# Slot tables of both expert stages: one-hot matrices built and scaled by one VectorE instruction per 128 tokens

## The diff under test

The GpSimd multiply and the ScalarE scaling are gone, with the tile `eqa` and their semaphores. VectorE writes both halves of `oha` itself, with `tensor_scalar`, which compares `iota` with a column of `cola` and multiplies by a second per-partition value; `ohb` is also made one tile of 128 tokens at a time. `part_id` becomes bf16.

```diff
-            eqa = [rb(f"eqa{i}", [P, TPH, P], BF16) for i in range(NOH)]
...
-                for n in range(NH):
-                    pool.wait_ge(matched, n + 1)
-                    tiles = slice(n % (NH // 2) * TPH, (n % (NH // 2) + 1) * TPH)
-                    nc.gpsimd.tensor_tensor(oha[n % NOH][:, :, 0, :], eqa[n % NOH][:],
-                                            c["tile_id"][:, tiles].unsqueeze(2).to_broadcast([P, TPH, P]),
-                                            ALU.mult).then_inc(hot_tile, 1)
...
-                for n in range(NH):
-                    act.wait_ge(matched, n + 1)
-                    nc.scalar.activation(oha[n % NOH][:, :, 1, :], eqa[n % NOH][:], ACT.Copy,
-                                         scale=c["part_id"][:]).then_inc(hot_part, 1)
...
-                hot_shape = [P, TPH, P]
-                iota = c["iota"][:].unsqueeze(1).to_broadcast(hot_shape)
                 for n in range(NH):
                     i, s = n // (NH // 2), n % NOH
-                    tiles = slice(n % (NH // 2) * TPH, (n % (NH // 2) + 1) * TPH)
-                    over_cols = lambda a: a[:, tiles].unsqueeze(2).to_broadcast(hot_shape)
                     if n >= NOH:
                         dve.wait_ge(placed, n - NOH + 1)
-                    nc.vector.tensor_tensor(eqa[s][:], iota, over_cols(cola[i]), ALU.is_equal).then_inc(matched, 1)
-                    nc.vector.tensor_tensor(ohb[s][:], iota, over_cols(colb[i]), ALU.is_equal).then_inc(hot, 1)
+                    for j in range(TPH):
+                        t = n % (NH // 2) * TPH + j
+                        at_a, at_b = cola[i][:, t:t + 1], colb[i][:, t:t + 1]
+                        nc.vector.tensor_scalar(oha[s][:, j, 0, :], c["iota"][:], at_a, c["tile_id"][:, t:t + 1],
+                                                ALU.is_equal, ALU.mult)
+                        nc.vector.tensor_scalar(oha[s][:, j, 1, :], c["iota"][:], at_a, c["part_id"][:],
+                                                ALU.is_equal, ALU.mult)
+                        last = nc.vector.tensor_scalar(ohb[s][:, j, :], c["iota"][:], at_b, None, ALU.is_equal)
+                    last.then_inc(hot, 1)
...
                 for n in range(NH):
                     pe.wait_ge(hot, n + 1)
-                    pe.wait_ge(hot_part, n + 1)
-                    pe.wait_ge(hot_tile, n + 1)
...
-            "part_id": sb("part_id", [P, 1]),
+            "part_id": sb("part_id", [P, 1], BF16),
```

More of the change, by code:

```diff
@@ L405, in moe @@
             topped, gate_chain, z_ready, gates_ready = (rs(n) for n in ("topped", "gate_chain", "z_ready", "gates_ready"))
-            matched, hot, hot_part, hot_tile, placed = (rs(n) for n in ("matched", "hot", "hot_part", "hot_tile", "placed"))
+            hot, placed = rs("hot"), rs("placed")
             next_raw = [rb(f"next_raw{n}", [P, KD, D]) for n in range(len(w_next))]
@@ L1352, in macaron @@
             "ident": sb("ident", [P, P]), "causal": sb("causal", [P, P]), "before": sb("before", [P, P], BF16),
-            "ones": sb("ones", [P, P], BF16), "iota": sb("iota", [P, P], BF16), "tile_id": sb("tile_id", [P, NT], BF16), "part_id": sb("part_id", [P, 1]),
+            "ones": sb("ones", [P, P], BF16), "iota": sb("iota", [P, P], BF16), "tile_id": sb("tile_id", [P, NT], BF16), "part_id": sb("part_id", [P, 1], BF16),
             "dummy_row": sb("dummy_row", [P, NCOL]), "rank": sb("rank", [P, E]),
```

## The computation

```python
idx1, idx2 = top two experts of each token by tokens @ wg          # E = 8
loc1 = jnp.cumsum(mask1, axis=0) - mask1
loc2 = jnp.cumsum(mask2, axis=0) - mask2 + jnp.sum(mask1, axis=0, keepdims=True)
f1 = idx1 * C + jnp.minimum(loc1_s, C - 1)                         # C = 2048 slots an expert
f2 = idx2 * C + jnp.minimum(loc2_s, C - 1)
disp = disp.at[f1].add(tokens * keep1[:, None])
disp = disp.at[f2].add(tokens * keep2[:, None])
h = jax.nn.gelu(jnp.einsum('ecd,edf->ecf', disp, w_gate), approximate=False)
eo = jnp.einsum('ecf,efd->ecd', h, w_down)
```

## Where the time went without the edit

| | before |
|---|---|
| time, median of 3 | 2500.87 us (2500.48 to 2501.19) |
| span of the profiled execution | 2500.2 us |
| mean granted TensorE clock | 0.932 |
| TensorE busy | 2204.4 us (88%) |
| VectorE busy | 1572.0 us (63%) |
| GpSimd busy | 1262.3 us (50%) |
| ScalarE busy | 796.8 us (32%) |

### One profiled run, no edit

One profiled execution on the slowest core, in us unless ns is written; L12 is line 12 of the kernel. 1 busy time (PEld: TensorE's weight loads), 2 busy tenths in 40 slices (PEclk: granted clock), 3 DMA queues, 4 the chain that ended last, 5 costly groups with the idle time before them and its releaser, 6 DMA issues. The chain is left out here.

```text
span 2500.2 us, 42766 instructions
## 1 busy us (share of the span) xinstructions
PE 2204.4 (88%) x15549; PEld 1902.0 (76%) x15549; DVE 1572.0 (63%) x3191; ACT 796.8 (32%) x1516; POOL 1262.3 (50%) x1183
## 2 busy tenths in 40 slices
PE   4248999999999994899999999725999999999997
PEld 3127999999999993777777777514999999999996
DVE  7884656656656654667767766695555555555554
ACT  3222323323323322333333333322233233233232
POOL 4565666666666664333433333364444444544444
PEclk8558999999999996999999999856999999999998
DMA  4462323323323322222322322321233233233333
GB/s 135 54 191 52 79 44 79 80 45 79 79 45 80 78 44 53 68 64 65 81 70 61 79 72 61 94 2 60 41 78 77 48 78 76 49 78 76 48 78 42
DMA packets 154529, 172.73 MB, mean 69 GB/s; under 512 B 40928, under 2 KB 134368, under 8 KB 154336
## 3 DMA queue, kind: packets, MB, share of 16 engines
q0 software_dynamic: 61760, 97.21, 20.9%
q1 hardware_dynamic: 92736, 75.10, 11.6%
HBM read 103.73 MB, written 62.20 MB: 66 GB/s over the span
## 5 line engine op out<-in xcount | busy, mean ns | idle before, releaser
L709 DVE CAST f_gh<-f_gelu 128x512 fp32r<-128x512 f32 x514 | 242.4, 472 | 614.3 <-ACT f_gelu L668 610.1
L668 ACT ACTIVATE f_gelu<-f_ps_up 128x512 f32<-128x512 f32 x514 | 307.7, 599 | 974.2 <-PE f_ps_up L71 974.2
L69 PE MATMUL f_ps_out<-f_wdh,f_gh 128*128 128x256 f32 x2048 | 576.1, 281 | 0.2 <-DVE f_gl L64 0.2
L71 PE MATMUL f_ps_out<-f_wdl,f_gh 128*128 128x256 f32 x2048 | 574.2, 280 | 0.0
L70 PE MATMUL f_ps_out<-f_wdh,f_gl 128*128 128x256 f32 x2048 | 572.7, 280 | 0.0
L69 PE MATMUL f_ps_up<-f_xh,f_wgh 128*128 128x512 f32 x1028 | 414.2, 403 | 5.7 <-DVE f_xl L64 5.7
L71 PE MATMUL f_ps_up<-f_xl,f_wgh 128*128 128x512 f32 x1028 | 408.3, 397 | 0.0
L70 PE MATMUL f_ps_up<-f_xh,f_wgl 128*128 128x512 f32 x1028 | 407.6, 396 | 0.0
L69 PEld LDWEIGHTS f_ps_out<-f_wdh,f_gh 128*128 128x128 f32 x2048 | 384.6, 188 | 28.7 <-DVE f_gl L64 6.5
L70 PEld LDWEIGHTS f_ps_out<-f_wdh,f_gl 128*128 128x128 f32 x2048 | 385.1, 188 | 23.3
L71 PEld LDWEIGHTS f_ps_out<-f_wdl,f_gh 128*128 128x128 f32 x2048 | 385.9, 188 | 0.0
(11 more groups left out here) (235 smaller groups left out, 3667.5 us busy)
## 6 DMA issues: line engine op xcount, KB each, us to landing
f_wg_raw<-in_w_gate SPq DMA_DIRECT2D x18, 1024.0 KB, 4.9
f_wd_raw<-in_w_down SPq DMA_DIRECT2D x18, 1024.0 KB, 8.6
a_qd<-a_q SPq DMA_DIRECT2D x512, 32.0 KB, 2.0
a_xb<-after_moe POOLq DMA_DIRECT2D x18, 512.0 KB, 4.6
out_rows<-a_x POOLq DMA_DIRECT2D x17, 512.0 KB, 5.1
dispatch_rows<-a_xn POOLq DMA_DIRECT2D x17, 512.0 KB, 3.8
r_x<-in_x SPq DMA_DIRECT2D x8, 1024.0 KB, 6.9
f_xg<-in_x,f_idx_row POOLq DMA_INDIRECT x136, 2.8
```

Source lines behind the costliest of these rows:

```text
L69: nc.tensor.matmul(out, ah, bh, start=first, stop=False)
L71: return nc.tensor.matmul(out, ah, bl, start=False, stop=final)
L668: nc.scalar.activation(g[s][:], ps_up[s][:], ACT.Gelu).then_inc(g_ready, 1)
L709: nc.vector.tensor_copy(gh[s][:], g[s][:]).then_inc(gh_ready, 1)
```

## Timing with the edit

The kernel now needs 1.2% more time.

The changed kernel took 2530.60 us (median of 4, 2529.59 to 2531.67) against 2501.03 us for the kernel before in the same comparison: 29.6 us more, ratio 1.0117 with a 95% interval of 1.0102 to 1.0131.

The account below looks back on a forecast made before the run. VectorE and GpSimd together were taken to bound the step; 24 instructions of 0.190 us a group made it some 75.1 us against 65.65, 9.4 us more in each of two stages, 19 in all: 2519 us, range 2455 to 2526.

Parts of the forecast that it names:

- VectorE and GpSimd together bound the step before: Expert stage, first comparison to copy of the finished table: these two engines bind it, 65.65 us for 16 groups.
- Nothing else of the stage fills the stretch: Same stretch: TensorE's eight matmuls take 1.86 of about 3.98 us a group; expert GEMMs can't start before the table.
- An instruction with two per-partition scalars costs 133 ns of stream: New 128-element VectorE instructions: single-rate stream 133 ns plus about 57 ns fixed, 190 ns each, an estimate.
- The 324 ns behind it: Spacing of the kernel's own 128x256 two-scalar instructions, split into 267 ns of stream and about 57 ns fixed.
- All 24 instructions of a group cost the same: VectorE, each group: 24 x 0.190 = 4.56 us against 3.98 before; 16 groups take 73.0 us.
- the 75.1 foreseen: Step time in us for each stage: 73.0 for 16 groups, plus last matmuls and hand-overs, against 65.65.
- 19 us more forecast: Whole kernel: 9.4 us more for each of the two stages, giving 2519 us.
- If the pointer forms in bf16 stream four per cycle: Faster rival: about 90 ns each, step about 37 us; stages gain 16 and 29 us, about 2455 us.
- The 45% put on a faster rate: Chance that bf16 pointer forms stream four per cycle (about 2455 us) or two (124 ns, about 2469 us).
- An instruction with immediates, 128 float32 elements in 0.23 us: 128x128 VectorE instruction with immediates: below the 0.28 us of single rate, so it looks like double rate.

## Review

### Why the prediction named the right side and too small a loss

The main cause of the measured loss: each of the 128-element instructions that were put on VectorE costs mostly a fixed time, of which about 0.06 us for every pointer scalar (a per-partition value that it reads). A group of 8 tiles needs 16 instructions of 0.22 us with two pointers and 8 of 0.17 us with one, 4.88 us, against 3.97 us for the group before. Over 16 groups and two stages that is 29 us; the kernel went from 2501.03 to 2530.60 us. Series of four equal instructions, set ahead of the loop, showed the parts: from start to start 0.10, 0.16 and 0.23 us with no, one and two pointers at 128 bf16 elements. By them 24 instructions without pointers are 2.4 us and 40 pointers another 2.4 us. Taking one of the two pointers from a third of the instructions, with the comparison and the multiply kept, brought the time down to 2513.60 us.

Point by point:

- VectorE and GpSimd together bound the step before: right. The wide comparison that took 2.91 us beside GpSimd's multiply took 1.22 us once the multiply was on VectorE too, as one instruction over 1024 elements, and the kernel took 2484.15 us against 2500.44 although VectorE had more to do.
- Nothing else of the stage fills the stretch, and the cost falls in full on the end: right. Both steps grew by 14.3 us, 28.6 of 29.6 us, and the copy of the start values, done by 165 us, played no part.
- An instruction with two per-partition scalars costs 133 ns of stream at one element per cycle of 1.04 ns and 57 ns of fixed cost, 190 ns: this step failed, and it is the term that put the time outside the range. The 324 ns behind it were measured at one width, 256 float32 elements, and split on the assumption of one element per cycle. At two widths they split otherwise: float32 runs two elements per cycle (0.26 us at 128, 0.46 us at 512), so the same 324 ns are 133 of stream and about 190 fixed. In bf16 the stream is four per cycle, 33 ns at 128, so one costs 0.22 us, not 0.19. The wrong split came near the true price by luck, because two errors of opposite sign nearly cancel at 128 elements: 100 ns too much of stream, 133 too little fixed.
- All 24 instructions of a group cost the same: wrong, and it hid part of the miss. The eight with one pointer cost 0.17 us, under the 0.19 assumed; the mean is 0.203 us. In all 384 instructions a stage, 13 ns each make the 5 us by which the step's 79.97 us exceeded the 75.1 foreseen, 10 us in two stages: 19 us more forecast, 29.6 measured.
- If the pointer forms in bf16 stream four per cycle, one costs about 90 ns and the kernel takes about 2455 us: the condition came true and the conclusion did not, since it carried over the 57 ns of fixed cost. An instruction of immediates alone does cost 0.10 us; two pointers bring it to 0.23. The 45% put on a faster rate stood on the same bad split.
- An instruction with immediates, 128 float32 elements in 0.23 us, beats the 0.28 us of single rate, so it looks like double rate while the pointer forms run at single: half right. Both run at double rate in float32; with two pointers the same size lasts 0.34 us, and the difference is the pointers.

That a loss was forecast at all is therefore in part luck: with the right rate and the wrong fixed cost the same sum gives a gain, 2455 us.

The division of labour does not lose the time. With GpSimd and ScalarE both out, but two comparisons and two multiplies over 1024 elements on VectorE, the kernel took 2495.84 us against 2501.61 for the kernel before, ratio 0.9977 (0.9967 to 0.9986). Nor do 24 pieces alone: at 0.10 us each they would be 2.4 us a group, under the 3.97 of before (an estimate from the series; no run has it, as the values compared differ by partition and need a pointer). It is the pieces with their 40 pointers.

### What to carry to other kernels

Before a duration is scaled to another width, measure it at two widths: one row gives only the sum of stream and fixed cost, and any split of it can look plausible. When wide instructions are cut into many of 128 elements, count instructions and pointer scalars, not elements: here 24 instructions with 40 pointers cost 4.88 us where four wide ones cost 3.80. When work is taken from a slow engine, ask also whether that engine holds up the fast one: taking GpSimd alone out of the step, with one wide multiply a group on VectorE in its place, gave 16 us (2484.15 against 2500.44).

### What the runs showed of the hardware

- A pointer scalar costs a VectorE `tensor_scalar` about 0.06 us an instruction, at 128 as at 1024 elements (0.10, 0.16 and 0.23 us with none, one and two at 128; 0.34, 0.40 and 0.46 at 1024).
- A pointer scalar doesn't lower the rate on SBUF operands: 0.26 ns an element in bf16 with none, one and two; 0.52 ns in float32 with two, as with immediates alone (1.43 - 0.63 us for four instructions over 384 more elements, 0.52 ns).
- A bf16 `tensor_tensor` with one input repeated along its innermost dimension took 1.13 us from start to start over 1024 elements, 1.10 ns an element with its fixed cost, against 0.39 us for a `tensor_scalar` of that size with one pointer. No run has it without the repetition, so that the repetition is the cause is not shown.
- VectorE's comparison of two tensors lasts 2.91 us beside GpSimd's multiply and 1.22 us without it; beside it, it ended 1.08 us after the multiply did.
